# Attention scores from 16 rows of fp32 in four row groups instead of 96-row bfloat16 stacks

**Profiler page.** One profiled execution on the slowest core, in us unless ns is written; L12 is line 12 of the kernel. 1 busy time (PEld: TensorE's weight loads), 2 busy tenths in 40 slices (PEclk: granted clock), 3 DMA queues, 4 the chain that ended last, 5 costly groups with the idle time before them and its releaser, 6 DMA issues.

```text
span 418.7 us, 6053 instructions
## 1 busy us (share of the span) xinstructions
PE 346.8 (83%) x2234; PEld 234.3 (56%) x2234; DVE 289.7 (69%) x675; ACT 198.1 (47%) x330; POOL 38.3 (9%) x52
## 2 busy tenths in 40 slices
PE   1899999999999999977797776856776676788797
PEld 1487989879798979843444353443323123234344
DVE  6835777878775977668786577886665565656763
ACT  1448564555465644525135378774433230644250
POOL 3000310101010101010000426220000000000000
PEclk9999999999999999989699989887888887999999
DMA  7940000000000000000000000000000000000002
GB/s 245 321 166 0 2 2 0 2 0 2 0 2 2 0 2 2 1 0 2 0 1 2 0 2 1 2 2 4 2 0 0 4 0 2 2 0 2 19 8 75
DMA packets 7332, 9.16 MB, mean 22 GB/s; under 512 B 1300, under 2 KB 6164, under 8 KB 7304
## 3 DMA queue, kind: packets, MB, share of 16 engines
q1 hardware_dynamic: 7304, 8.79, 6.4%
HBM read 7.64 MB, written 1.05 MB: 21 GB/s over the span
## 4 chain that ended last, share of the span: by engine, by line
PE 50%; DVE 34%; ACT 9%; issue 4%; DMA 1%; SPq 1%; POOL 0%; DVEq 0%; ACTq 0%; POOLq 0%
PE bank L373 10%; DVE nmx L1267 7%; PE bank L487 6%; PE bank L499 5%; PE bank L603 5%; PE bank L385 3%; PE bank L614 3%; PE bank L365 2%; DVE scratch L1168 2%; PE bank L450 2%; DVE region L1176 2%; PE bank L590 2%; PE bank L466 2%; PE bank L473 2%; PE bank L566 2%
## 5 line engine op out<-in xcount | busy, mean ns | idle before, releaser
L891 ACT ACTIVATE scratch<-bank 128x1024 f32<-128x1024 f32 x32 | 31.7, 1025 | 55.2 <-PE bank L590 55.1
L1267 DVE TENSOR_REDUCE nmx<-bank 128x2 f32<-128x512 f32 x64 | 40.1, 680 | 19.4 <-PE bank L566 19.3
L487 PE MATMUL bank<-xnT,W 128*128 128x512 f16 (+1 forms) x192 | 44.7, 387 | 2.0 <-DVE scratch L1168 1.9
L566 PE MATMUL bank<-region 96*128 96x256 bf16 x128 | 24.3, 295 | 19.7 <-DVE nmx L1267 16.5
L373 PE MATMUL bank<-xnT,Wq 128*128 128x128 f32 x256 | 32.0, 279 | 2.4 <-DVE scratch L1118 2.4
L487 PEld LDWEIGHTS bank<-xnT,W 128*128 128x128 f16 (+1 forms) x192 | 18.8, 102 | 26.8 <-issue 9.4
L373 PEld LDWEIGHTS bank<-xnT,Wq 128*128 128x128 f32 x256 | 29.9, 192 | 5.0 <-DVE scratch L1118 4.8
L373 PEld LDWEIGHTS bank<-xnT,Wk 128*128 128x128 f32 x256 | 31.8, 200 | 1.5 <-issue 0.7
L373 PE MATMUL bank<-xnT,Wk 128*128 128x128 f32 x256 | 32.5, 283 | 0.0
L566 PEld LDWEIGHTS bank<-region 96*128 96x128 bf16 x128 | 10.1, 101 | 38.6 <-DVE nmx L1267 30.7
L499 PE MATMUL bank<-W,region 128*128 128x256 f16 x192 | 26.3, 284 | 5.1 <-DVE region L1176 4.9
(11 more groups left out here) (154 smaller groups left out, 693.8 us busy)
## 6 DMA issues: line engine op xcount, KB each, us to landing
Wk<-in_wk SPq DMA_DIRECT2D x1, 1024.0 KB, 7.9
Wq<-in_wq SPq DMA_DIRECT2D x1, 1024.0 KB, 7.9
out<-Xe SPq DMA_DIRECT2D x8, 128.0 KB, 1.7
region<-in_w1t SPq DMA_DIRECT2D x1, 704.0 KB, 8.5
region<-in_w2t SPq DMA_DIRECT2D x1, 704.0 KB, 9.0
region<-in_w3t SPq DMA_DIRECT2D x1, 640.0 KB, 8.9
Xe<-in_x SPq DMA_DIRECT2D x4, 128.0 KB, 2.2
Xe<-in_x SPq DMA_DIRECT2D x1, 512.0 KB, 4.8
```

Source lines behind the costliest of these rows:

```text
L487: last = nc.tensor.matmul(bank[0:r, up_bank(g) + j, :], w[:, k, m * P:m * P + r], xp[:, k, c * HT:(c + 1) * HT], start=(k == 0 and part == ...
L566: last = nc.tensor.matmul(bank[:, a % 2, h2 * T:(h2 + 1) * T], qkT[0:SK, 2 * g + h2, k0 + qt * P:k0 + (qt + 1) * P], qkT[0:SK, QH + g, k0: ...
L891: nc.scalar.activation(prob[:, u % SLOTS, :, :].rearrange("p k n -> p (k n)"), bank[:, b0:b0 + 2, :].rearrange("p a n -> p (a n)"), ACT.Ex ...
L1267: nc.vector.tensor_reduce(nmx[:, a // 8, 2 * g:2 * g + 2], bank[:, a % 2, :].rearrange("p (h k) -> p h k", h=2), AX_X, ALU.max, negate=Tru ...
```

**Timings so far.**

| | before |
|---|---|
| median of 3 runs | 418.58 us (417.98 to 424.96) |
| profiled execution | 420.52 us, span 418.7 us |
| TensorE, weight load, VectorE, ScalarE busy | 346.8, 234.3, 289.7, 198.1 us |
| TensorE's mean granted clock (1 is 2.4 GHz) | 0.942 |
| chain that ended last | PE 50%, DVE 34%, ACT 9%, issue 4% |

**Task.**

```python
q = (x @ wq).reshape(bs, S, 16, 16)      # 16 query heads of 16 values
k = (x @ wk).reshape(bs, S, 8, 16)       # 8 key heads, each for two query heads
v = (x @ wv).reshape(bs, S, 8, 16)
q = _apply_rope(q, cos, sin)
k = _apply_rope(k, cos, sin)
...
scores = jnp.einsum('bhsd,bhtd->bhst', q, k_e) * inv_sqrt_d
...
probs = jax.nn.softmax(scores.astype(jnp.float32), axis=-1).astype(scores.dtype)
out = jnp.einsum('bhst,bhtd->bhsd', probs, v_e)
return out.reshape(bs, S, 256) @ wo
```

**Change tried.** q and k are kept in fp32 and are not split. A tile's rotated values go to a buffer of six blocks of 128 columns, in which four heads stand at columns 0, 32, 64 and 96; one fp32 transpose of a block puts those four heads at partitions 0, 32, 64 and 96, the four row groups of TensorE. A score product now contracts 16 rows (17 with the maximum and the row of ones), and the unit of the loop becomes two key heads in different row groups with one tile of keys. The row maxima need no split, and are transposed in fp32; their transfer is four DMAs a batch in place of three. Row-score steps run from tile 2 on, and 22 of the 64 stand ahead of the loop. The rows of ones come from one memset of the buffer.

```diff
-            def turn_stack(t):
...
-                for j in range(3):
...
-                    pb = bank[0:SK, 4 + j, :].bitcast(BF16)
-                    for h in range(8):
-                        last = nc.tensor.transpose(
-                            pb[:, h * P:(h + 1) * P],
-                            stk[:, t % 2, 8 * j + h, :, :].rearrange("p s d -> p (s d)"), identb[:, :])
...
+            def turn_qk(t):
...
+                b0 = 4 + 2 * (t % 2)
+                for r in range(QB):
+                    last = nc.tensor.transpose(bank[:, b0, r * P:(r + 1) * P],
+                                               rot[:, t % 2, r * P:(r + 1) * P], ident)
...
             def row_scores(a):
...
-                    last = nc.tensor.matmul(bank[:, a % 2, h2 * T:(h2 + 1) * T],
-                                            qkT[0:SK, 2 * g + h2, k0 + qt * P:k0 + (qt + 1) * P],
-                                            qkT[0:SK, QH + g, k0:k0 + T], start=True, stop=True)
+                rows = slice(j * VT, j * VT + HD)
+                for i in range(2):
+                    last = nc.tensor.matmul(bank[:, a % 2, i * T:(i + 1) * T],
+                                            qT[rows, 2 * half + i, k0 + qt * P:k0 + (qt + 1) * P],
+                                            kT[rows, half, k0:k0 + T], start=True, stop=True)
...
-            def scores(u):
...
-                for kt in range(TT):
-                    dst = bank[:, 2 + 2 * (u % 2) + kt, :].rearrange("p (h q) -> p h q", h=2)
-                    last = nc.tensor.matmul(dst, qkT[:, QH + g, k0 + kt * P:k0 + (kt + 1) * P],
-                                            qkT[:, 2 * g:2 * g + 2, k0:k0 + T], start=True, stop=True)
+            def scores(s):
...
+                for i in range(2):
+                    j = 2 * pair + i
+                    rows = slice(j * VT, j * VT + HD + 1)
+                    dst = bank[:, 2 + 2 * (s % 2) + i, :].rearrange("p (h q) -> p h q", h=2)
+                    last = nc.tensor.matmul(dst, kT[rows, half, k0 + kt * P:k0 + (kt + 1) * P],
+                                            qT[rows, 2 * half:2 * half + 2, k0:k0 + T], start=True, stop=True)
...
-            def stacked(t):
-                for j in range(2):
-                    act.wait_ge(sems["stk_ps"], 3 * t + j + 1)
-                    nc.scalar.activation(qkT[0:SK, 8 * j:8 * j + 8, t * P:(t + 1) * P],
-                                         bank[0:SK, 4 + j, :].bitcast(BF16).rearrange("p (h q) -> p h q", q=P),
-                                         ACT.Copy).then_inc(sems["qT_in"], 1)
+            def turned_qk(t):
...
+                nc.scalar.activation(qT[:, :, t * P:(t + 1) * P], bank[:, b0, :].rearrange("p (r q) -> p r q", q=P),
+                                     ACT.Copy).then_inc(sems["qT_in"], 1)
...
+                nc.scalar.activation(kT[:, :, t * P:(t + 1) * P],
+                                     bank[:, b0 + 1, 0:KB * P].rearrange("p (r q) -> p r q", q=P),
+                                     ACT.Copy).then_inc(sems["kT_in"], 1)
...
-                nc.scalar.activation(s2[:, 0:QH, 0:3, :], q2[:, 0:QH, None, :].broadcast_to([P, QH, 3, HD]), ACT.Copy)
-                nc.scalar.activation(s2[:, QH:, 0:4:3, :], q2[:, QH:, None, :].broadcast_to([P, VH, 2, HD]), ACT.Copy)
-                nc.scalar.activation(s2[:, QH:, 5, :], q2[:, QH:, :], ACT.Copy).then_inc(sems["hi_in"], 1)
...
-                nc.scalar.activation(s2[:, 0:QH, 3:5, :], r2[:, 0:QH, None, :].broadcast_to([P, QH, 2, HD]), ACT.Copy)
-                nc.scalar.activation(s2[:, QH:, 1:5:3, :], r2[:, QH:, None, :].broadcast_to([P, VH, 2, HD]),
-                                     ACT.Copy).then_inc(sems["lo_in"], 1)
...
             def rotate(t):
...
-                nc.vector.tensor_tensor(ra[:, t % 2, :, :], ra[:, t % 2, :, :], rb[:, t % 2, :, :],
-                                        ALU.add).then_inc(sems["rot_in"], 1)
...
+                dst = rot[:, t % 2, :].rearrange("p (r j x) -> p j r x", j=4, x=VT)
+                for r, h in ((slice(0, QB), slice(0, QH)), (slice(QB, RT), slice(QH, QH + VH))):
+                    last = nc.vector.tensor_tensor(
+                        dst[:, :, r, 0:HD], ra[:, t % 2, h, :].rearrange("p (j r) d -> p j r d", j=4),
+                        rb[:, t % 2, h, :].rearrange("p (j r) d -> p j r d", j=4), ALU.add)
+                last.then_inc(sems["rot_in"], 1)
```

More of the change, by code:

```diff
@@ L41 @@
 QK = (QH + VH) * HD
-PARTS = 6
-SK = PARTS * HD
-SM = SK + 3
 VT = 2 * HD
+QB, KB = QH // 4, VH // 4
+RT = QB + KB
 SLOTS = 8
@@ L91, in build @@
         hTl = region[:, HID:2 * HID].bitcast(F16).rearrange("p (m t) -> p m t", m=FT)
-        qkT = region[0:SM, :].bitcast(BF16).rearrange("p (h t) -> p h t", t=NTOK)
+        qT = region[:, 2 * HID:2 * HID + QB * NTOK].rearrange("p (r t) -> p r t", r=QB)
+        kT = region[:, 2 * HID + QB * NTOK:].rearrange("p (r t) -> p r t", r=KB)
         W1 = sb("W1", [P, KC, F], F16)
@@ L105, in build @@
         off_u, off_w = (cf[0:GS + 3, 3 * P + 2 * TT * HD + j:3 * P + 2 * TT * HD + j + 2] for j in (0, 2))
-        identb = sb("identb", [P, P], BF16)
         ones = sb("ones", [P, P])
@@ L141, in build @@
         hf = scratch[:, 3, :].rearrange("p (s t) -> p s t", s=2)
-        stk = scratch[:, 0:3, :].rearrange("p a n -> p (a n)").bitcast(BF16)[:, 0:2 * PARTS * QK]
-        stk = stk.rearrange("p (a h s d) -> p a h s d", a=2, s=PARTS, d=HD)
+        rot = scratch[:, 0:2, 0:RT * P]
         qk, ra, rb = (scratch[:, j, 0:2 * QK].rearrange("p (a h d) -> p a h d", a=2, d=HD) for j in (3, 4, 5))
@@ L170, in build @@
         nmx = sb("nmx", [P, NT, QH])
-        nmr = sb("nmr", [P, TT, QH])
-        nm3 = sb("nm3", [P, TT, 3, QH], BF16)
-        mT = sb("mT", [3 * QH, B, T], BF16)
+        mT = sb("mT", [QH, B, T])
         rden = sb("rden", [P, 2, T // 32])
@@ L185, in build @@
         w_const = sem("w_const")
-        identity_b = sem("identity_b")
         fills = sem("fills")
@@ L207, in build @@
                 "ycen_in ysq_in var_in lv_in root_in z_in silu_step ez_in ys_in ytr_ps yT_in wo_ps "
-                "qkv_ps qk_in v_in rope_b rope_used rot_in hi_in mid_in lo_in stk_in stk_ps qT_in kT_in "
-                "unit_rows "
-                "row_ps max_in nm3_in mT_ps mT_in row_parts sc_ps prob_in pv_ps "
+                "qkv_ps qk_in v_in rope_b rope_used rot_in qT_ps kT_ps qT_in kT_in "
+                "row_ps max_in mT_ps mT_in row_parts sc_ps prob_in pv_ps "
                 "oq_in oT_in bo_ps").split():
@@ L249, in build, with row_of @@
         ROWS = TT * VH
-        ROWS_EARLY = ROWS + 4
+        ROWS_EARLY = ROWS + 6
         TURN_AT = UNITS - 2
         def rows_at(t):
-            return range(4 * (t - 3), 4 * (t - 2)) if t >= 3 else ()
+            return range(4 * (t - 2), min(4 * (t - 1), ROWS_EARLY)) if t >= 2 else ()
+        def row_of(a):
+            return a // ROWS, a // 8 % 2, a // 4 % 2, a % 4
         def next_row(u):
@@ L301, in _ @@
                 sp.dma_start(Wqkv[:, :, a:b], chunks(w)).then_inc(w_att, 16)
-            sp.dma_start(Wob[:, :, :], chunks(bwo)).then_inc(w_att, 16)
+            for j in range(4):
+                sp.dma_start(Wob[j * VT:(j + 1) * VT, :, :],
+                             bwo[j * 2 * VT:(j + 1) * 2 * VT, :].rearrange("(k x) n -> x k n", k=KC)).then_inc(w_att, 16)
             for b in range(B):
                 sp.wait_ge(sems["mT_in"], b + 1)
-                for part in range(3):
-                    sp.dma_start(qkT[SK + part:SK + part + 1, 0:QH, b * T:(b + 1) * T],
-                                 mT[part * QH:(part + 1) * QH, b, :]).then_inc(sems["row_parts"], 16)
+                for j in range(4):
+                    sp.dma_start(qT[j * VT + HD:j * VT + HD + 1, :, b * T:(b + 1) * T],
+                                 mT[j * QB:(j + 1) * QB, b, :]).then_inc(sems["row_parts"], 16)
             for t in range(NT):
@@ L535, in qkv @@
                 last.then_inc(sems["qkv_ps"], 1)
-            def turn_stack(t):
-                pe.wait_ge(sems["stk_in"], t + 1)
-                if t == 0:
+            def turn_qk(t):
+                pe.wait_ge(sems["rot_in"], t + 1)
+                if t == 1:
                     pe.wait_ge(sems["res_in2"], NT)
-                for j in range(3):
[L542 to L545, removed]
-                    pb = bank[0:SK, 4 + j, :].bitcast(BF16)
-                    for h in range(8):
-                        last = nc.tensor.transpose(
-                            pb[:, h * P:(h + 1) * P],
-                            stk[:, t % 2, 8 * j + h, :, :].rearrange("p s d -> p (s d)"), identb[:, :])
-                    last.then_inc(sems["stk_ps"], 1)
+                if t >= 2:
+                    pe.wait_ge(sems["qT_in"], t - 1)
+                    pe.wait_ge(sems["kT_in"], t - 1)
+                b0 = 4 + 2 * (t % 2)
+                for r in range(QB):
```

(143 more changed lines are left out.)

**Outcome.** The edit cost 7.7% of the run time.

The changed kernel takes 451.39 us (median of four, 449.13 to 456.13) against 421.74 us for the kernel before in the same comparison: 1.0774 times as long, with an interval of 1.0626 to 1.0921. (Both kernels sometimes run in a slower state, and the ratio compares fast runs alone, so it is not the quotient of the two medians.) It is slower, by about 30 us. The profiled execution spans 447.3 us, where that of before spans 418.7 us.

A forecast was written before the change was run, and what follows sets the result against it. The prediction priced a preparation chain passing between TensorE, ScalarE and VectorE, and a loop where the maxima wait for bank refills. It took 418.6 - 17 + 4, near 405 us, range 388 to 424.

The forecast's parts named there:

- faster by over 2%: Whole kernel: the outcome given a chance of 0.57, against 0.22 for within 2% and 0.21 for slower.
- 17 us off the preparation: First rotation to first score products, 54 us: copies, stack evictions, residue subtractions and 24 transposes a tile go, saving 17 us.
- The work that it named: Preparation: 21.9 us of ScalarE copies and evictions go, replacements cost under half, and the maxima's transfer is covered.
- added 4 us to the loop: Attention loop: slower bank refills, partly hidden, add 4 us over 22 steps of the loop.
- the price of an fp32 row step: Attention loop: an fp32 product of 512 columns takes 0.91 us; two row-score steps before took 0.85 us.
- The refill of a bank: Attention loop: one row step's two products share a group, so refills grow from about 0.4 to 0.9 us, some hidden.
- The overlap that the forecast relied on: Attention loop: heads in different row groups overlap, so eight fp32 products take 1.85 us, not 7.3.
- the rival that the forecast named: Attention loop: row groups do not overlap, adding some 45 us against 17 saved, about 446 us; slower had chance 0.21.

**Why the prediction was wrong.**

The forecast was 405 us and faster by over 2% as the likeliest case, and the kernel takes 451.39 us. The main cause is that the score products in fp32 made TensorE the engine that the rest waits for, for most of the loop at half of its clock. With the same layout and order and bfloat16 operands the kernel takes 400.54 us (one run), 51 us less. And the products' few rows keep the clock down: the kernel before, with 16 rows in place of 96 or 99 in its score products and a smaller scale of the exponential, went from 418.54 to 430.80 us (one run) as its granted clock from 280 to 380 us fell from 0.85 to 0.65.

The forecast took 17 us off the preparation. The work that it named did go (the evictions of q and k are 7.8 us of ScalarE, where it had 21.9 us of evictions and copies before, and the maxima's transfer is covered), but the preparation became 4.4 us longer, 58.7 for 54.3 us. ScalarE's and VectorE's relief was turned into waits for TensorE: four fp32 row steps a tile and, at the low clock, projections of 3.71 us a tile where the full clock gives 1.72. With bfloat16 operands the preparation was 11 us shorter than before, so part of the gain was there and the fp32 products took it back.

The forecast added 4 us to the loop; it grew by 26.5 us, from 85.8 to 112.3. This is the term that failed, and its mistake is the price of an fp32 row step. The forecast set 0.9 us against about 0.4 us before, a factor of two, but the two prices belong to two clocks: 0.91 us for 512 columns was read from projections of 128 rows at the full clock, and 0.4 us from row steps in a stretch at 0.50. At the full clock a row step of the kernel before took 0.23 us, so at equal clocks the factor is four. In the chain of the kernel before, a unit's value products (L603) and a row step (L566):

```profile
309.17 3.54 PE bank L603 x16
...
313.25 0.23 PE bank L566 x2
```

The refill of a bank, two products in the same group, took 2.1 us at the low clock in place of 0.9, and it was forecast as partly hidden behind the 1.29 us of two maxima. In the first units of the loop it is not hidden. VectorE waits 1.56 us for each pair of row steps and then works 1.29 us, and the two alternate, since the row steps write the two banks that the maxima free. Such a unit takes 2.85 us where it took 1.70 before, at the same low clock. The forecast also counted 22 row steps in the loop; it has 42, two in each of 21 units.

Not every unit loses as much. Behind value products, where the clock is at 1.00, a unit starts 1.0 us after the last one (313.91 to 314.94 us), and before it was 0.9 (302.35 to 303.23). By the start of the 23rd unit, when neither kernel has row steps left, the loop is 20.2 us behind, and the ten units that follow add 6.3 us with scores, value products and output projections alone; at the low clock an output projection there takes 3.71 us (at 391.28), where one took 1.73 before (at 365.78).

The overlap that the forecast relied on is there. At the full clock the four score products of two units take 1.08 us together; one behind the other, with 128 rows, they take 2 x 1.72 us. That is 3.2 times. The Trainium skill (TensorE: Matmul & The Clock Gate, Measured speedup vs the span model) gives 3.07 for four products of 32 rows and 512 columns, and the trace agrees. So the rival that the forecast named, groups that do not overlap, did not happen, and that its 446 us lies near the result is chance. What ended on the slow side was the clock, which the forecast did not price: the profile before already showed value products of one unit at 3.54 us and of another at 1.85 us, two prices for the same work, and the forecast used the lower one.

That the clock in the loop follows the rows and not TensorE's idle time is seen in both directions. From 300 to 303 us of the changed kernel TensorE is busy for 3.00 of 3.00 us at a clock of 0.50. With 32 rows in each product the clock of the 100 us from 280 us on went from 0.57 to 0.69 and the time to 443.62 us; with all 128 rows, which takes the overlap away, it was 1.00 and the time 448.89 us. Idle time lowers the clock as well: in the preparation TensorE is busy for 4.2 of the 9 us from 237 us on, the clock falls, and the projection behind it takes 3.78 us whatever the rows of the scores. Passes and clock multiply, and how the loss would divide between them over the whole loop stays open: no run has both the overlap and the full clock. With two and four 128-row products added to each unit the clock rose from 0.58 to 0.66 and 0.76, and the time to 456.50 and 458.47 us.

**What to carry to other kernels.**

Before a product is moved to fewer rows, look at what the granted clock does where such products run, and price everything on TensorE in that stage at the lower level too, the untouched products included. Two prices are compared only after the clock of both rows has been read. An fp32 product should be set against the wait that it feeds: here it lay in a loop of two banks with VectorE, where at the low clock a refill counts in full. A layout that removes work of two engines can still lose if what it puts on the third is in the chain; the same layout with one pass for each product was the fast one, at 400.54 us.

**What the runs showed of the hardware that was not expected.**

TensorE, busy without a gap, was granted 0.50 of its clock while its products had 16 or 17 rows, in fp32 (300 to 303 us of the changed kernel), and the clock of the kernel before fell from 0.85 to 0.65, in bfloat16, as its score products went from 96 or 99 rows to 16. Products of 128 rows one behind the other at 2.4 GHz and the overlap of row groups, mostly at 1.2 GHz, came to the same time for the whole kernel, 448.89 and 451.39 us.

Work that TensorE did in addition cost less than its own time where it raised the clock: 128 added products of 128 rows, 31 us by the 0.97 us that four of them took at the full clock (an estimate), made the kernel some 7 us longer (458.47 for 451.39 us), as the clock from 290 to 375 us rose from 0.58 to 0.76.
